# A two-layer perceiver kernel: attention output projected over packed pieces of 128 rows, expert weights fetched after the last scores, score maxima redistributed over the steps

**Profiler page.** How to read it: one execution, slowest core, us unless ns; L and a number is a source line. 1 busy time by engine, 2 the same in 40 slices (tenths; PEclk the granted TensorE clock), 3 DMA queues, 4 the chain that set the end, 5 groups by cost and what they waited for, 6 DMA issues and landing times.

```text
span 720.4 us, 13888 instructions
## 1 busy us (share of the span) xinstructions
PE 646.4 (90%) x5785; PEld 400.7 (56%) x5785; DVE 534.5 (74%) x817; ACT 409.7 (57%) x503; POOL 78.4 (11%) x84
## 2 busy tenths in 40 slices
PE   3696899999999789898999999999999999988997
PEld 3442566667665444455666666665656666544332
DVE  3566987884346667799888989889898843277997
ACT  1353678778112406566767677776767883512553
POOL 2705800000000000000000000000000000740121
PEclk9898999999999799999999999999999999999999
DMA  9304300000230000000000000000000003500000
GB/s 226 62 1 119 79 2 1 2 1 3 71 80 1 0 1 0 1 1 2 2 1 2 1 2 1 2 2 1 2 1 2 2 1 83 183 0 1 1 1 15
DMA packets 25688, 17.24 MB, mean 24 GB/s; under 512 B 14084, under 2 KB 23556, under 8 KB 25604
## 3 DMA queue, kind: packets, MB, share of 16 engines
q1 hardware_dynamic: 25621, 16.30, 8.8%
HBM read 16.02 MB, written 0.26 MB: 23 GB/s over the span
## 4 chain that ended last, share of the span: by engine, by line
PE 59%; DVE 27%; issue 5%; ACT 5%; POOL 2%; DMA 1%; SPq 0%; DVEq 0%; ACTq 0%
DVE Pl L508 7%; PE PS L336 6%; PE PS L337 6%; PE PS L338 6%; PE PS L312 6%; PE PS L351 5%; PE PS L355 5%; PE PS L353 4%; PE PS L814 4%; DVE mx L516 3%; PE PS L390 3%; DVE Qh L521 2%; PE PS L326 2%; DVE rows L694 2%; DVE Ql L1301 2%
## 5 line engine op out<-in xcount | busy, mean ns | idle before, releaser
L508 DVE TENSOR_TENSOR Pl<-pool,Ph 128x1024 f16<-128x1024 f32 (+1 forms) x136 | 167.2, 1230 | 32.5 <-ACT Ph L466 31.8
L516 DVE TENSOR_REDUCE mx<-PS 128x1 f32<-128x401 f32 (+1 forms) x272 | 152.7, 581 | 38.4 <-PE PS L312 35.0
L457 ACT ACTIVATE pool<-PS 128x1024 f32<-128x1024 f32 (+1 forms) x136 | 139.0, 1022 | 63.5 <-PE PS L338 62.3
L466 ACT ACTIVATE Ph<-pool 128x1024 f16<-128x1024 f32 (+1 forms) x136 | 143.7, 1056 | 43.7 <-PE PS L355 42.6
L351 PE MATMUL PS<-ctxNh,Ph 128*128 128x97 f16 (+1 forms) x1088 | 157.1, 206 | 9.4 <-DVE pool L552 5.9
L355 PE MATMUL PS<-ctxNh,Pl 128*128 128x97 f16 (+1 forms) x1088 | 156.8, 207 | 0.0
L353 PE MATMUL PS<-ctxNl,Ph 128*128 128x96 f16 (+1 forms) x1088 | 156.4, 205 | 0.0
L351 PEld LDWEIGHTS PS<-ctxNh,Ph 128*128 128x128 f16 (+1 forms) x1088 | 105.8, 97 | 29.8 <-ACT Ph L466 10.5
L353 PEld LDWEIGHTS PS<-ctxNl,Ph 128*128 128x128 f16 (+1 forms) x1088 | 105.6, 97 | 12.8
L336 PE MATMUL PS<-Qh,ctxTh 104*128 104x512 f16 (+3 forms) x272 | 104.3, 383 | 1.5 <-DVE Qh L521 1.3
L355 PEld LDWEIGHTS PS<-ctxNh,Pl 128*128 128x128 f16 (+1 forms) x1088 | 105.6, 97 | 0.0
(11 more groups left out here) (249 smaller groups left out, 845.4 us busy)
## 6 DMA issues: line engine op xcount, KB each, us to landing
pool<-in_ctx_dram SPq DMA_DIRECT2D x8, 432.0 KB, 3.7
ctxTh<-in_L_ffn_w_dram SPq DMA_DIRECT2D x12, 256.0 KB, 5.5
pool<-in_ctx_dram SPq DMA_DIRECT2D x8, 144.0 KB
pool<-in_L_xattn_Wq_dram SPq DMA_DIRECT2D x2, 512.0 KB, 4.6
pool<-in_L_xattn_Wo_dram SPq DMA_DIRECT2D x2, 512.0 KB, 9.4
ctxTl<-in_L_ffn_w_dram SPq DMA_DIRECT2D x4, 256.0 KB, 6.0
pool<-in_L_xattn_Wkv_dram SPq DMA_DIRECT2D x2, 384.0 KB, 8.8
ch<-in_ch_dram SPq DMA_DIRECT2D x1, 552.0 KB, 8.5
```

The costliest lines, as they stand in the source:

```text
L457: nc.scalar.activation(P32[0:n, at], PS[0:n, at], ACT.Exp).then_inc(t.sem("exp"), 1)
L466: nc.scalar.activation(Ph[0:n, at], P32[0:n, at], ACT.Copy).then_inc(t.sem("p_high"), 1)
L508: nc.vector.tensor_tensor(Pl[0:n, at], P32[0:n, at], Ph[0:n, at], ALU.subtract).then_inc(t.sem("p_low"), 1)
L516: nc.vector.tensor_reduce(mx[:, b % 2, k:k + 1], o[:, 0:t.slices[k % t.ns][1]], X, ALU.max)\
```

**Old kernel.**

- Time, median of 3: 724.6 us (724.42 to 725.94)
- Profiled execution: its time, and its span: 722.19 us, 720.4 us
- Mean granted TensorE clock: 0.981 of 2.4 GHz
- Busy share of the span: PE 90%, DVE 74%, ACT 57%, POOL 11%
- Chain that ended last, by engine: PE 59%, DVE 27%, issue 5%, ACT 5%, POOL 2%
- Queries and the products Wv Wo, layer 0: 34 to 58 us
- Attention of layer 0 (32 steps), then its projection: to 180 us, to 196 us
- Queries of layer 1, attention of layer 1 (104 steps): 271 to 291 us, to 604 us
- One sequence of layer 1, from one normalisation on VectorE (343.1) to the next (382.2): 39.1 us
- Low parts of consecutive steps in it begin at: 384.03, 386.84, 389.97, 393.42, 396.10, 398.95 us
- Projection of layer 1 to the next layer norm's rows: 604.4 to 635.6 us
- The four tensor_scalar of a layer norm's rows (line 694), elsewhere: 1.13 us
- Four products Wv Wo (eight passes) among the queries of layer 0: 1.11 us
- Granted clock from 240 to 260 us (gate of the feed-forward block, products Wv Wo of layer 1): 0.76

**Computes.**

```python
# cross-attention, both layers (layer 0 on a layer norm with gamma and beta, and with a mask)
q, k, v = xn @ Wq, context @ Wk, context @ Wv          # 16 heads of 64
attn = softmax((q_h @ k_h.T) * 64 ** -0.5)             # 64 x 1601 for each sequence and head
out  = concat_h(attn @ v_h) @ Wo + bo
...
# mixture of experts (layer 1)
h = relu(einsum('ecd,edh->ech', buf, w1) + b1)         # 8 experts, 128 -> 512
y = einsum('ech,ehd->ecd', h, w2) + b2                 # 512 -> 128
yov = relu(xf @ ow1 + ob1) @ ow2 + ob2                 # the ninth, for tokens over capacity
```

**Modification.** Three parts. (1) The 8 blocks of 96 features that belong to one row are transposed as 6 pieces of 128 columns, and Bp holds, for even and odd heads apart (r), the matching 128 rows of Wv Wo: 12 products in place of 16, 6 transposes in place of 8 for each sequence, copies of 384 columns in place of 512. A piece spans two heads, so Bp is made of two products for each piece that add up, over WvT with gaps of zeros that GpSimd fills (24 products in place of 16 in each layer). (2) The experts' weights are fetched when the last exponential is done, not after the last normalisation; ScalarE splits five of them ahead of the last rows and two ahead of the bias of the projection; GpSimd splits seven ahead of the layer norm "l4" and the last two after its rows; 12 filling products stand in place of 50. (3) In attentions over all 13 chunks, the step with the shift and the first step of a sequence have one maximum each, the others up to three (four for sequence 1).

```diff
 TAILS = NCH - TAIL0
 GROUP = 3
+PACKS = BLOCKS * CD // P
 GROUPS = TAIL0 // GROUP
 LAST = KEYS - (NCH - 1) * P
...
         pool32 = sb("pool32", [P, 11 * 1024])
         P32 = pool32[:, 0:2048]
-        rowsO = pool32[:, 2048:2048 + BLOCKS * CD].rearrange("p (j d) -> p j d", j=BLOCKS)
+        flatO = pool32[:, 2048:2048 + BLOCKS * CD]
+        rowsO = flatO.rearrange("p (j d) -> p j d", j=BLOCKS)
         Ph = sb("Ph", [P, 2 * ROWS], F16)
         Pl = sb("Pl", [P, 2 * ROWS], F16)
-        On = pool32[:, 3072:3072 + HEADS * TOK].rearrange("p (b h s) -> p b h s", b=B, h=HEADS)
+        On = pool32[:, 3072:3072 + B * 2 * PACKS * S].rearrange("p (b c r s) -> p b c r s", b=B, c=PACKS, r=2)
         wraw = pool32[:, 3072:]
...
         WqT = wraw[:, 4096:5120].rearrange("p (g n) -> p g n", g=8)
         WkT = wraw[:, 5120:5120 + 8 * CD].rearrange("p (g n) -> p g n", g=8)
-        WvT = wraw[:, 6144:6144 + 8 * CD].rearrange("p (g n) -> p g n", g=8)
+        WvTz = wraw[:, 6144:6144 + 17 * CD]
+        WvT = WvTz[:, CD:].rearrange("p (g n) -> p g n", g=8)[:, :, 0:CD]
...
                     .rearrange("p (c d) -> p c d", c=TAIL0) for r in range(2)]
         Ah = wraw[:, 0:HEADS * CD].rearrange("p (h n) -> p h n", h=HEADS)
-        Bh = sb("Bh", [P, HEADS, D])
+        Bp = sb("Bp", [P, 2, PACKS, D])
         xs = sb("xs", [P, TILES, D])
         rows = sb("rows", [P, 2 * TOK])
...
                     end = (nb - 1) * n + n - 5
                     begin = max(end - n + 1, 0)
+                    room = [g for g in range(begin, end + 1) for _ in range(self.room(g, end - begin + 1))]
                     for u in range(self.units):
-                        self.events[begin + u * (end - begin + 1) // self.units].append(("max", nb, u))
+                        self.events[room[u * len(room) // self.units]].append(("max", nb, u))
                 for b in range(B):
                     for half in range(2):
...
                 every += [("rows", B - 1, half) for half in range(2)]
                 self.place = {e: k for k, e in enumerate(every)}
+
+            def room(self, g, steps):
+
+                if self.tail:
+                    return 1
+                if g % self.n == self.n - 4 or g and g % self.n == 0:
+                    return 1
+                return 3 if steps == self.n else 4
             def sem(self, what):
...
             else:
                 pe.wait_ge(t.sem("normed"), b + 1)
-                for j in range(4):
-                    ins = nc.tensor.transpose(o[0:CD, j * P:(j + 1) * P], rowsO[:, 4 * k + j, :], ident)
+                for c in range(PACKS // 2):
+                    at = (PACKS // 2 * k + c) * P
+                    ins = nc.tensor.transpose(o[:, c * P:(c + 1) * P], flatO[:, at:at + P], ident)
             ins.then_inc(t.written(e)[0], 1)
...
                 pe_misc(pe, t, e)
-        def pe_heads_out(t, seqs, heads):
+        def pe_heads_out(t, seqs):
             o = bank(0)[:, seqs.start * S:seqs.stop * S]
-            for h in heads:
-                ins = nc.tensor.matmul(o, Bh[0:CD, h, :], On[0:CD, seqs, h, :], start=(h == 0), stop=(h == HEADS - 1))
+            for c in range(PACKS):
+                for r in range(2):
+                    ins = nc.tensor.matmul(o, Bp[:, r, c, :], On[:, seqs, c, r, :], start=(c == 0 and r == 0),
+                                           stop=(c == PACKS - 1 and r == 1))
             return ins
...
             pe.wait_ge(*t.free(("rows", B - 2, 0)))
             pe.wait_ge(*t.free(("rows", B - 2, 1)))
-            pe_heads_out(t, ready[0], range(HEADS))
+            pe_heads_out(t, ready[0])
             for half in range(2):
                 pe_misc(pe, t, ("rows", B - 1, half))
             for half in range(2):
                 pe.wait_ge(*t.free(("rows", B - 1, half)))
-            pe_heads_out(t, ready[1], range(HEADS)).then_inc(sem("heads_p"), 1)
+            pe_heads_out(t, ready[1]).then_inc(sem("heads_p"), 1)
         def act_exp(act, t, g):
...
                 if t is not att1 and b >= B - 2:
                     act.wait_ge(sem("ctx_nl"), B + b + 1)
-                nc.scalar.activation(On[0:CD, b, 8 * k:8 * k + 8, :].rearrange("p h s -> p (h s)"), o[0:CD, :],
+                half = slice(PACKS // 2 * k, PACKS // 2 * (k + 1))
+                nc.scalar.activation(On[:, b, half, :, :].rearrange("p c r s -> p (c r s)"), o[:, 0:PACKS // 2 * P],
                                      ACT.Copy).then_inc(t.free(e)[0], 1)
...
                 if g + 2 < B * t.n:
                     act_high(act, t, g + 2)
+            if t is att1:
+                act_experts(act, 0, 5)
             for half in range(2):
                 act_misc(act, t, ("rows", B - 1, half))
...
         def act_experts(act, e0, e1):
+            act.wait_ge(sem("x1_out"), B * NCH)
             for e in range(e0, e1):
                 act.wait_ge(sem(f"ex{e}"), 32)
...
             pe.wait_ge(sem("wTs"), 6 * layer(tag) + (6 if which else 4))
+            if which:
+                pe.wait_ge(sem("fills"), 8 if layer(tag) else 5)
             for k in parts:
...
                 if len(banks) == 2 and (which or k >= 2):
                     pe.wait_ge(sem("abs"), 8 * layer(tag) + 4 * which + max(k - 1, 0))
-                for i in range(4):
-                    h = 8 * (k // 2) + 2 * i + k % 2
-                    r = slice(DH * (h % 2), DH * (h % 2) + DH)
-                    if which == 0:
-                        ins = nc.tensor.matmul(o[:, i * P:i * P + CD], WqT[r, h // 2, :], WkT[r, h // 2, :],
-                                               start=True, stop=True)
-                    else:
-                        ins = nc.tensor.matmul(o[0:CD, i * P:(i + 1) * P], WvT[r, h // 2, :], Wo[r, h // 2, :],
-                                               start=True, stop=True)
+                r = slice(DH * (k % 2), DH * (k % 2) + DH)
+                for i in range(4 if which == 0 else 0):
+                    j = 4 * (k // 2) + i
+                    ins = nc.tensor.matmul(o[:, i * P:i * P + CD], WqT[r, j, :], WkT[r, j, :], start=True, stop=True)
+                for c in range(PACKS // 2 if which else 0):
+                    for j in (c, c + 1):
+                        at = CD + 2 * CD * (4 * (k // 2) + j) + c * P - j * CD
+                        ins = nc.tensor.matmul(o[:, c * P:(c + 1) * P], WvTz[r, at:at + P], Wo[r, 4 * (k // 2) + j, :],
+                                               start=(j == c), stop=(j == c + 1))
                 ins.then_inc(sem("absp"), 1)
...
                     copy(Ah[:, h0:h0 + 7:2, :], src[:, :, 0:CD], DH ** -0.5).then_inc(sem("abs"), 1)
                 else:
-                    copy(Bh[0:CD, h0:h0 + 7:2, :], src[0:CD, :, :], 1.0).then_inc(sem("abs"), 1)
+                    half = slice(PACKS // 2 * (k // 2 - 2), PACKS // 2 * (k // 2 - 1))
+                    copy(Bp[:, k % 2, half, :], src[:, 0:PACKS // 2, :], 1.0).then_inc(sem("abs"), 1)
         def dve_absorb(dve):
...
             sp.wait_ge(sem("heads_p"), 1)
             load_absorb(sp, "w1", a["L1_xattn_Wq"], a["L1_xattn_Wk"], a["L1_xattn_Wv"], a["L1_xattn_Wo"])
-            sp.wait_ge(sem("x1_normed"), B)
+            sp.wait_ge(sem("x1_exp"), B * NCH)
             for e in range(SELS):
                 f1, f2 = ("L1_ffn_w1", "L1_ffn_w2") if e < EXPERTS else ("L1_ffn_ow1", "L1_ffn_ow2")
...
             n3 = ctxNl[:, :].rearrange("p (c f) -> p c f", f=CPAD)
             nc.gpsimd.memset(n3[:, :, CD:CPAD], 0.0).then_inc(sem("fills"), 1)
+            gaps = WvTz.rearrange("p (g n) -> p g n", n=CD)[:, 0::2, :]
+            nc.gpsimd.memset(gaps, 0.0).then_inc(sem("fills"), 1)
             for b in range(B):
...
             for at in (0, 1536):
                 nc.gpsimd.memset(tq[:, at:at + TOK], 0.0).then_inc(sem("fills"), 1)
-            for tag in ("l1", "l2", "l3"):
-                pool_ln(pool, tag)
+            pool_ln(pool, "l1")
+            pool.wait_ge(sem("heads_p"), 1)
+            nc.gpsimd.memset(gaps, 0.0).then_inc(sem("fills"), 1)
+            pool_ln(pool, "l2")
+            pool_ln(pool, "l3")
             pool_attention(pool, att1)
-            pool.wait_ge(sem("w_high"), 1)
+            pool.wait_ge(sem("x1_exp"), B * NCH)
             nc.gpsimd.memset(tl[:, 2560:3072], 0.0).then_inc(sem("fills"), 1)
-            pool_experts(pool, 0, 4)
+            pool_experts(pool, 0, 7)
             pool_ln(pool, "l4")
-            pool_experts(pool, 4, SELS)
+            pool.wait_ge(sem("ln_rows"), nth("l4"))
+            pool_experts(pool, 7, SELS)
             pool_ln(pool, "l5")
...
             nc.scalar.activation(yT[:, :], bank(6), ACT.Copy).then_inc(sem("yT3"), 1)
             act_attention(act, att1)
-            act_experts(act, 0, 4)
+            act_experts(act, 5, 7)
             act_heads_out(act, 2, vcol[:, V_BO + 1:V_BO + 2])
-            act_experts(act, 4, SELS)
+            act_experts(act, 7, SELS)
```

(8 more changed lines are left out.)

**Predicted.** Bounds: nearly full TensorE and VectorE in attention 1, then a serial projection, residual and layer norm chain containing GpSimd's splits. Terms -11 - 3.6 - 1.5 - 5 + 2 + 2.5 = -16.6 gave 708 us, 8 in 10 between 701 and 715.

**Effect.** Run time went down by 2.5%.

| | before | after |
|---|---|---|
| Time, median of 4 runs on one chip | 725.3 us (724.4 to 727.7) | 708.5 us (703.6 to 708.9) |
| Ratio, 95% interval | | 0.9752 (0.9714 to 0.979) |
| Profiled execution's span | 720.4 us | 707.1 us |

Two executions of the kernel before that took 958 and 1111 us at granted clocks of 0.65 and 0.56 are in none of the medians of this document.

A forecast was written before the change was run, and what follows sets the result against it.

The forecast's parts named there:

- The wall at GpSimd: End of attention 1: fetching 5.1 us earlier lets seven splits end near 622.4, rows near 624.5 instead of 635.6: -11 us.
- the projection hides behind GpSimd there: End of attention 1: the projection itself ends earlier, but GpSimd's splitting hides this, so no gain of its own was counted.
- The projection of layer 0: Projection in layer 0: a quarter of 10.39 and of 3.82 us saved, -3.6 us.
- its attention: Attention 0: shorter rows copies and transposes, -1.5 us.
- Attention 1: Attention 1: moved maxima and two transposes fewer give 0.7 us for each of seven sequences, -5 us; the least sure term.
- The way to slower that was feared: Attention 1: eleven three-maxima steps at 3.45 us each, a sequence some 43.5 us, kernel about 744 us; chance of slower 0.02.
- What is given back: Eight more products Wv Wo per layer: +2 us among layer 0's queries, +2.5 in layer 1's chain at a lower clock.

**Why the prediction was right, and which of its steps missed.**

The forecast was 708 us (701 to 715), against 725.3 before; measured were 708.5. The main cause of the outcome is the end of attention 1: from its last normalisation to the end of the next layer norm's rows it takes 18.1 us and not 30.8. With the fetch, the order of the splits and the number of fillers changed alone, that stage fell by 9.4 us, more than any other part gave; packing alone shortens it by 2.9. That forecast and median agree to half a us is luck: the terms as measured below add up to -19.2 us and not to the -16.6 of the forecast, while the medians lie 16.8 apart (15 to 21 by the interval of the ratio). The end of attention 1 gave 1.7 us more than forecast and the products of layer 1 cost 1.8 less, attention 1 gave 0.9 less, and the spread of the executions hid what remained. Point by point:

**The wall at GpSimd (forecast -11, measured -12.7).** The forecast was that GpSimd's splits hold up the reciprocal root and slow the row operations, and that an earlier fetch takes both away. That was right. Before, the reciprocal root waited 2.0 us behind the fourth split, and then four VectorE row operations took 8.4 us beside the next splits. With nothing changed but that the later splits wait for these rows, they took 1.11 us, so the contention is shown. It also shows which operations suffer: an fp32 tensor_scalar from SBUF to SBUF and a scalar_tensor_tensor with two SBUF inputs (0.69 to 2.09 us), while the residual, which reads PSUM (0.69 us), and the statistics (0.87 us) keep their times beside running splits. The Trainium skill says in "GPSIMD Engine Reference" (Specifications) that GpSimd shares its SBUF interfaces with VectorE and contends with VectorE instructions "in a 2-port perf mode or with two SBUF inputs"; by that rule, the trace agrees for the scalar_tensor_tensor, which has two SBUF inputs; in which mode the tensor_scalar ran it does not show.

**The step left out: TensorE's own queue.** The forecast took the rows' end for the start of the next step. But TensorE stood in 50 filling products (10.96 us) that ended only 2.0 us before the slow rows did. With the splits held back and the 50 kept, the kernel took 724.4 us for 725.5, no gain clear of noise; in the whole change, 50 in place of 12 cost 7.7 us at this place and the kernel took 712.8 us. The sum came out right only because the change cuts them as well. Nor are 12 fillers and held splits enough without the earlier fetch: that kernel took 723.9 us for 724.5, since five splits then fall on the next VectorE operations. So holding splits back pays only where most of them are done ahead, which the earlier fetch allows.

**The step that was wrong: "the projection hides behind GpSimd there".** It does not. With only the fetch, the order of the splits and the fillers changed, GpSimd was idle for 2.5 us until the variances came, so the projection set the end; packed, it brought them to 15.9 us after the normalisation, where the seventh split ends at 15.8. The packing is worth 3.3 us more in this place (21.4 to 18.1). The forecast put the stage at 19.7 us with the packing worth nothing: without it the stage stayed 1.7 us above that, with it it came out 1.6 under, which it could only because GpSimd was ready 1.8 us earlier than forecast.

**The projection of layer 0 (forecast -3.6, measured -3.8) and its attention (-1.5, -1.3).** The forecast took a quarter off the projection for 12 products in place of 16. The price of a product went with its columns, not with how many of the 128 rows it fills: 16 products of 96 rows took 10.39 and 3.82 us, 12 of 128 rows took 7.81 and 2.93.

**Attention 1 (forecast -5, measured -4.1).** Moving the maxima alone gave 3.3 us of it, fewer transposes and shorter copies alone 0.8; the two add up to the whole. A sequence went from 39.07 to 38.40 us, the 0.7 forecast, but for five distances between normalisations and not for seven: the one after them gained nothing (35.6 and 35.7 us) and the last 0.2 (30.7 and 30.5). The waits of attention 1 point the same way; first the kernel before, from 310 to 600 us (us in total, times, longest):

```profile
PEld PS L312 <- DVE mx L516: 11.9, 15, 1.1
...
PE PS L312 <- DVE mx L516: 4.7, 9, 0.7
...
PE PS L351 <- DVE pool L552: 2.7, 7, 0.4
```

and after, from 310 to 590 us:

```profile
PEld PS L324 <- DVE mx L534: 6.4, 10, 0.7
PE PS L364 <- DVE pool L570: 5.5, 7, 0.9
...
PE PS L324 <- DVE mx L534: 1.0, 4, 0.3
```

For a free maximum bank TensorE's matmuls wait 1.0 us in place of 4.7 and its weight loads, which run beside them, 6.4 in place of 11.9; the wait for the normalisation rises by 2.8, and takes part of it back. The way to slower that was feared, eleven steps with three maxima at 3.45 us each, did not come. There are only eight such steps, as 32 maxima less two leave 30 for eleven steps, and the plan before had six of them already. In one sequence after the change, the stretches between two low parts in which VectorE reduces three maxima take 2.80 to 2.86 us, but for one with a copy of the rows in it (3.45) and one with the first operations of the shift (3.27).

**What is given back (forecast +2 and +2.5).** Among the queries of layer 0 each of four groups of products took 1.60 us for 1.11, +2.0 as forecast. In layer 1 they took 7.8 us for 7.0, and the whole step between two scalings 14.4 for 13.7: +0.7. That term was mis-sized: before, TensorE had also waited 1.2 us there for ScalarE's copies, and after the change it does not. The clock played into it too: the granted clock fell to 0.50 from about 239 us before, 1 us into the products, and from 242.5 after, 2 us into them; with 50 fillers kept and a clock of 1.00 up to 242, the same 24 products took 6.5 us. So +0.7 is the price in these two executions, not a fixed one.

**What the profiled execution leaves over.** The start (up to the second normalisation of layer 0) came 5.8 us later and the middle (from the projection of layer 0 to the queries of layer 1) took 2.6 us more, of which only 2.0 and 0.7 are shown to be the products. In five kernels without the pieces, whose code is the same up to there, the second normalisation began between 99.8 and 104.4 us, and the middle took 74.3 to 76.0 us; in three with the pieces it began between 102.7 and 105.6, and the middle took 73.9 to 77.1, with the granted clock of 200 to 220 us at 1.00 in some and 0.91 in others. So the rest is of the size that unchanged code varies by; what sets it was not tried. The two profiled spans differ by 13.3 us and the medians by 16.8, as the profiled execution before was 3.1 us under its median and the one after 0.5 over. The three parts alone multiply to 0.9814 against 0.9752 measured together; their intervals cover the difference.

**What to carry to other kernels.**

Where a wait is taken away, follow the next three queues behind it in the same trace: here the fillers ended 2.0 us before the slow rows, and freeing the rows, or the rows and the fillers, gave 0.1 and 0.2%, neither clear of noise. Elementwise work that is given to GpSimd is not free where VectorE runs operations such as the two kinds that were slowed here; put it into VectorE's idle stretches, and hold the rest behind the critical operations. Filling products that keep TensorE's clock are sized for one wait, and have to be cut whenever that wait gets shorter.

**What the runs showed of the hardware that was not expected.**

- A VectorE operation that collided with a split ended when that split did, and a little more. Four row operations that follow one another in 1.1 us took 2.1 us each beside splits of 2.1 us. A scalar_tensor_tensor of 0.69 us took 2.09, 1.57 or 0.89 us, as it began 1.6, 1.0 or 0.3 us before the running split ended, and each time it ended 0.55 us after it. The small operation that makes the variances (128x4) took 0.34 us for 0.17, up to the end of the split beside it. Most splits kept their 2.13 us, but the two beside operations of 0.55 us (which took 2.2 and 2.3) took 2.57 and 2.30.
- After 12 fillers and 2.9 us of idleness TensorE was granted 0.53 over the next 5 us, close to its level of 1.2 GHz, and two fp32 products of 512 columns took 2.09 us for 1.14. In the whole change, where it was idle for 0.83 us, the clock stayed at 1.00. Idle time alone does not tell it: with only the fetch, the order of the splits and the fillers changed, TensorE had waited no longer than 0.82 us at a time from 620 us on, and still had 0.59 from 628 to 630 and 0.56 from 630 to 632 us, in the filling products themselves.
